# Second cross-attention reordered on all engines, with row products on ScalarE, low weights in sixteen pieces and constant key rows by one transfer

### Which function is being tuned?

```python
def _L0_forward(x, xf):                       # xf: ctx_2048, for both layers
    for n in (1, 2):                          # two cross-attentions, 16 heads of 128
        h = layer_norm(x) * ln_scale[n] + ln_offset[n]
        q, k, v = h @ wq[n] + bq[n], xf @ wk[n] + bk[n], xf @ wv[n] + bv[n]
        k, v = concat(k, bias_k[n]), concat(v, bias_v[n])     # one more key and value
        x = x + (softmax(q k^T / sqrt(128)) v) @ wo[n] + bo[n]
    h = layer_norm(x)
    return x + gelu(h @ w_fc1 + b_fc1) @ w_fc2 + b_fc2        # width 1024

def _L1_forward(x, latents, mask):            # x: ctx_2048, latents: result of the above
    h = concat(x, latents)                    # 320 keys, 16 heads of 16
    q, k, v = latents @ q_w + q_b, ...        # k, v from h @ kv_w + kv_b
    a = softmax(where(mask, q k^T / 16, -inf)) v
    y = rmsnorm(a @ out_w + out_b + latents) * postnorm_w
    return gelu(y @ w1 + b1) @ w2 + b2 + latents
```

### Which lines change?

Layer 1's lists are put in another order on TensorE, ScalarE, VectorE and GpSimd. The products `bvw` of groups 4 to 7 go from GpSimd to ScalarE, a head at a time. The 7 warm-up matmuls ahead of `E(4)` go; those around the first MLP's norm fall from 9 and 7 to 5 and 5. GpSimd waits for `hTl_done` before its row additions of group 5. It makes all low weights in 16 pieces of 256 columns, and VectorE makes none. The second MLP's high weights move into the first MLP's loop on ScalarE. The constant rows of the stacked keys come by one DMA in place of 8 copies on ScalarE. The stores into `vctx` and `stacker` are reordered.

```diff
-WARM_FOLD, WARM_LOGITS = 2, 7
-WARM_NORM, WARM_TURN = (9, 8), (7, 5)
+W_HIGH_AFTER = (2, 3, 4, 5)
+WARM_FOLD = 2
+WARM_NORM, WARM_TURN = (5, 8), 5
...
+        W_LOW = tuple(slice(i * D, (i + 1) * D) for i in range(2 * FC))
...                                                        # SyncE
             mlp_loads(1)
+            sp.wait_ge(sem("single_rows"), 3)
+            sp.wait_ge(sem("wkl_done"), G)
+            sp.wait_ge(sem("logit_mm"), G)
+            sp.dma_start(Kst[SINGLE].bitcast(F32), single[SINGLE].unsqueeze(1).broadcast_to([P - ROWS, PAIRS_1, 2, N1])
+                         ).then_inc(sem("kconst_in"), 16)
...                                                        # GpSimd
+            def low_weights(n, chunks):
+                for c in chunks:
+                    pool.wait_ge(sem("w_hi_done"), 4 * n + c // 4 + 1)
+                    nc.gpsimd.tensor_tensor(w_lo[n][:, W_LOW[c]], w_full[n][:, W_LOW[c]], w_hi[n][:, W_LOW[c]].bitcast(F32),
+                                            ALU.subtract).then_inc(sem(f"w_lo_done{n}"), 1)
...
-            row_constant(NG - 1); query_bias(NG)
+            row_constant(NG - 1); query_bias(NG); row_constant(NG)
             root(1)
-            query_bias(5); row_constant(4); row_constant(5); query_bias(6); query_bias(7); row_constant(6); row_constant(7)
-            low_weights(0, (0,))
+            query_bias(5)
+            pool.wait_ge(sem("hTl_done"), 2 * DC)
+            row_constant(5); query_bias(6); row_constant(6, (0, 1)); low_weights(0, range(4)); row_constant(6, (2, 3))
+            query_bias(7); row_constant(7); low_weights(0, range(4, 16))
             root(2)
...                                                        # TensorE
-            A(6)
-            pe.wait_ge(sem("sub_done"), NG)
-            keep_warm(WARM_LOGITS, LOG)
-            E(4); A(7); E(5); Tkv(6); C(5); Tkv(7); Bk(6); Ft(4); C(6); E(6); Bk(7); Gv(4); Ft(5); E(7)
-            Ft(6); C(7); Gv(5); Gv(6); Ft(7); R(1); Gv(7)
+            A(6); E(4); Tkv(6); C(5); E(5); Bk(6); Ft(4); A(7); E(6); Tkv(7); C(6); Bk(7); Ft(5); Gv(4); E(7)
+            Ft(6); C(7); Gv(5); R(1); Ft(7); Gv(6); Gv(7)
...
-                        pe.wait_ge(sem(f"w_lo_done{n}"), 1)
+                        pe.wait_ge(sem(f"w_lo_done{n}"), FC)
...
+                    pe.wait_ge(sem(f"w_lo_done{n}"), FC + f + 1)
...                                                        # ScalarE
+            def weighted_bias(g, heads):
+                if heads[0] == 0:
+                    w_in(act, g, "o")
+                    act.wait_ge(sem("rowc_done"), GH * (g - 1))
+                for h in heads:
+                    A_(bvw[:, g % 2, h], wring(g, "o")[:, h * D:(h + 1) * D], ACT.Copy,
+                       scale=const("biasv", g * GH + h, g * GH + h + 1)).then_inc(sem("bvw_done"), 1)
...
-            kv_out(6); exp(4); kv_out(7); vw_hi(5); exp(5); bqk_high(6); wk_hi(6); bqk_high(7); pt_hi(4); vw_hi(6); wk_hi(7); exp(6)
-            pt_hi(5); w_high(0, 0); pt_hi(6); exp(7); w_high(0, 1); vw_hi(7); pt_hi(7); w_high(0, 2); w_high(0, 3)
-            for part in range(len(W_PART)):
-                w_high(1, part)
+            turned_norm(1); weighted_bias(5, (0, 1)); kv_out(6); weighted_bias(5, (2, 3)); exp(4); vw_hi(5); bqk_high(6)
+            weighted_bias(6, (0, 1)); w_high(0, 0); wk_hi(6); exp(5); pt_hi(4); weighted_bias(6, (2, 3)); kv_out(7)
+            weighted_bias(7, (0, 1)); w_high(0, 1); vw_hi(6); bqk_high(7); exp(6); wk_hi(7); pt_hi(5); weighted_bias(7, (2, 3))
+            w_high(0, 2); pt_hi(6); exp(7); vw_hi(7); w_high(0, 3); pt_hi(7)
...
-                    if n == 0:
-                        act.wait_ge(sem("single_rows"), 3)
-                        A_(Kst[SINGLE, f], single[SINGLE], ACT.Copy).then_inc(sem("kconst_done"), 1)
+                    if n == 0 and f in W_HIGH_AFTER:
+                        w_high(1, W_HIGH_AFTER.index(f))
...                                                        # VectorE
-            maxima(4); less_max(4); sums(4); weights(4); maxima(5); kv_turned(6); less_max(5); kv_turned(7); vw_lo(5); sums(5)
-            wk_lo(6); weights(5); pt_lo(4); vw_lo(6); maxima(6); less_max(6); wk_lo(7); sums(6); weights(6)
-            pt_lo(5); maxima(7); less_max(7); pt_lo(6); sums(7); weights(7); vw_lo(7); pt_lo(7)
+            maxima(4); less_max(4); kv_turned(6); sums(4); weights(4); vw_lo(5); maxima(5); less_max(5); wk_lo(6); sums(5)
+            pt_lo(4); weights(5); maxima(6); kv_turned(7); less_max(6); vw_lo(6); sums(6); wk_lo(7); weights(6); pt_lo(5)
+            maxima(7); less_max(7); pt_lo(6); sums(7); weights(7); vw_lo(7); pt_lo(7)
...
-                if n == 0:
-                    low_weights(3)
...
-            low_weights(2)
             norm_stats(2)
```

More of the change, by code:

```diff
@@ L54 @@
 LN_EPS, RMS_EPS = 1e-5, 1e-6
-MASKED = -1e30
+MASKED = -2.0 ** 100
 PRODUCTS = [(0, 0), (0, 1), (1, 0)]
@@ L184, in build_program @@
         kT = sb("kT", [P, LAYERS * H, T1], c=part1)
-        vT = sb("vT", [P, LAYERS * H, T], c=part1)
+        vT = sb("vT", [P, NG * GH, T], c=part1)
         kv_raw = sb("kv_raw", [P, 2, 2 * GH * T], c=part1)
@@ L193, in build_program @@
         VW_lo = sb("VW_lo", [P, NG, PAIRS, D], F32R, c=part1)
-        bvw = sb("bvw", [P, GH, D], c=part1)
+        bvw = sb("bvw", [P, 2, GH, D], c=part1)
         rowc = sb("rowc", [P, LAYERS, D], c=part1)
@@ L292, in group_loads @@
                     if kind == "o":
-                        wait(sp, "bvw_done", g - SLOTS + 1)
+                        wait(sp, "bvw_done", GH * (g - SLOTS + 1))
                     sp.dma_start(wring(g, kind), a["wgroups"][g, KINDS.index(kind)]
@@ L312, in mlp_loads @@
                 sp.wait_ge(sem("kfold_mm"), SLOTS + n + 1)
-                sp.wait_ge(sem("bvw_done"), SLOTS + n + 1)
+                sp.wait_ge(sem("bvw_done"), GH * (SLOTS + n + 1))
                 sp.wait_ge(sem("vfold_mm"), SLOTS + n + 1)
@@ L368, in query_bias, with row_constant @@
                                         ).then_inc(sem("bqkl_done"), 1)
[L370 to L378, removed]
+            def row_constant(g, heads=range(GH)):
+                if g < NG:
+                    w_in(pool, g, "o")
+                    wait(pool, "rowc_done", GH * (g - 1))
+                    nc.gpsimd.tensor_tensor(bvw[:, g % 2], wring(g, "o").rearrange("p (h d) -> p h d", d=D),
+                                            const("biasv", g * GH, (g + 1) * GH).unsqueeze(2).broadcast_to([P, GH, D]), ALU.mult
+                                            ).then_inc(sem("bvw_done"), GH)
+                for h in heads:
+                    pool.wait_ge(sem("bvw_done"), GH * (g + 1) if g < NG else GH * g + h + 1)
                     wait(pool, "rowc_done", GH * g + h)
-                    nc.gpsimd.tensor_tensor(rowc[:, g // NG], rowc[:, g // NG], bvw[:, h], ALU.add
+                    nc.gpsimd.tensor_tensor(rowc[:, g // NG], rowc[:, g // NG], bvw[:, g % 2, h], ALU.add
                                             ).then_inc(sem("rowc_done"), 1)
@@ L391, in _ @@
                 query_bias(g); row_constant(g - 1)
-            row_constant(NG - 1); query_bias(NG)
+            row_constant(NG - 1); query_bias(NG); row_constant(NG)
             root(1)
-            query_bias(5); row_constant(4); row_constant(5); query_bias(6); query_bias(7); row_constant(6); row_constant(7)
-            low_weights(0, (0,))
+            query_bias(5)
+            pool.wait_ge(sem("hTl_done"), 2 * DC)
+            row_constant(5); query_bias(6); row_constant(6, (0, 1)); low_weights(0, range(4)); row_constant(6, (2, 3))
+            query_bias(7); row_constant(7); low_weights(0, range(4, 16))
             root(2)
+            pool.wait_ge(sem("hTl_done"), 3 * DC)
+            nc.gpsimd.memset(vctx[:], 0.0).then_inc(sem("vctx_ones"), 1)
+            pool.wait_ge(sem("vctx_ones"), 1)
+            for e in range(2):
+                nc.gpsimd.memset(vctx[e * T:(e + 1) * T, e::2, 1, :], 1.0).then_inc(sem("vctx_ones"), 1)
             pool.wait_ge(sem("av_mm"), G)
-            pool.wait_ge(sem("rstd_done"), LAYERS + 1)
             pool.wait_ge(sem("ident_done"), 1)
+            pool.wait_ge(sem("vctx_ones"), 3)
             for e in range(2):
@@ L413, in _ @@
             pool.wait_ge(sem("single_rows"), 3)
[L414 to L422, removed]
+            for kind in range(4):
+                nc.gpsimd.memset(stacker[:, kind].bitcast(F32), 0.0).then_inc(sem("stacker_zero"), 1)
+            pool.wait_ge(sem("stacker_zero"), 4)
             for j, halves in enumerate(PRODUCTS):
@@ L448, in _ @@
                         pool.wait_ge(sem(f"{name}1_lo"), 1)
-            low_weights(1, (0, 1))
+            low_weights(1, range(2 * FC))
             root(3)
@@ L520, in C @@
                         h = 2 * j + e
-                        ins = mm(ps[T * e:T * e + T, VWB, j * D:(j + 1) * D], vT[:, g * GH + h, :],
```

(27 more changed lines are left out.)

### Where does the old version spend its time?

One profiled execution on the slowest core, in us unless ns is written; L12 is line 12 of the kernel. 1 busy time (PEld: TensorE's weight loads), 2 busy tenths in 40 slices (PEclk: granted clock), 3 DMA queues, 4 the chain that ended last, 5 costly groups with the idle time before them and its releaser, 6 DMA issues. The chain is left out here.

```text
span 166.7 us, 3074 instructions; the slowest of 8 cores (165.7 to 166.7 us)
## 1 busy us (share of the span) xinstructions
PE 155.5 (93%) x1166; PEld 122.0 (73%) x1166; DVE 107.2 (64%) x209; ACT 80.6 (48%) x147; POOL 83.8 (50%) x97
## 2 busy tenths in 40 slices
PE   6899889999999999999798999979998999989993
PEld 2368568889797757789787479859986675746992
DVE  0451574766784687897997796556988865315841
ACT  3042423434252250382468679934888668363520
POOL 4140088969982399859979395043998000010000
PEclk9999999999999999999999999999999999999999
DMA  3899999999999507999500000000000000000001
GB/s 59 261 317 332 314 337 369 321 338 334 356 310 296 199 0 228 259 291 409 206 0 0 0 0 4 0 0 0 4 0 0 2 4 0 0 0 0 4 0 63
DMA packets 6641, 23.42 MB, mean 140 GB/s; under 512 B 739, under 2 KB 1763, under 8 KB 5988
## 3 DMA queue, kind: packets, MB, share of 16 engines
q1 hardware_dynamic: 6628, 23.24, 43.0%
HBM read 22.98 MB, written 0.26 MB: 139 GB/s over the span
## 5 line engine op out<-in xcount | busy, mean ns | idle before, releaser
L380 POOL TENSOR_TENSOR rowc<-rowc,bvw 128x256 f32<-128x256 f32 x32 | 24.9, 777 | 2.5
L346 POOL TENSOR_TENSOR rstd<-vareps,mhalf 128x2 f32<-128x2 f32 x4 | 2.8, 703 | 32.5 <-DVE vareps L1254 20.4
L456 PE MATMUL ps<-ring,ctxT 128*64 128x256 f32 x128 | 16.0, 387 | 0.9 <-DMA ring<-in_wgroups 0.9
L456 PE MATMUL ps<-warm 128*128 128x512 bf16 x54 | 15.4, 437 | 1.3 <-POOL warm L333 1.3
L456 PEld LDWEIGHTS ps<-kT,ring 128*128 128x128 f32 x128 | 14.9, 192 | 2.1 <-issue 2.1
L456 PE MATMUL ps<-kT,ring 128*128 128x65 f32 x128 | 15.4, 273 | 1.0 <-issue 0.8
L374 POOL TENSOR_TENSOR bvw<-ring,consts 128x1024 f32<-128x1024 f32 x8 | 16.1, 2009 | 0.4
L354 POOL TENSOR_TENSOR w_lo<-ring,w_hi 128x2048 fp32r<-128x2048 f32 x3 | 14.3, 4755 | 0.8 <-ACT w_hi L918 0.6
L1226 DVE TENSOR_REDUCE mx<-ps 128x2 f32<-128x640 f32 x16 | 13.0, 824 | 1.8 <-PE ps L456 1.4
L456 PEld LDWEIGHTS ps<-ring,ctxT 128*64 128x64 f32 x128 | 8.5, 136 | 5.9 <-issue 1.7
L456 PEld LDWEIGHTS ps<-warm 128*128 128x128 bf16 x54 | 5.7, 110 | 9.0 <-issue 4.2
(11 more groups left out here) (174 smaller groups left out, 428.0 us busy)
## 6 DMA issues: line engine op xcount, KB each, us to landing
ring<-in_wgroups SPq DMA_DIRECT2D x32, 512.0 KB, 15.2
ring<-in_wmlp SPq DMA_DIRECT2D x4, 1024.0 KB, 10.6
l1w<-in_l1w SPq DMA_DIRECT2D x1, 1024.0 KB, 14.4
rows_bc<-in_rows SPq DMA_DIRECT2D x4, 128.0 KB, 11.9
x_sb<-in_x SPq DMA_DIRECT2D x1, 256.0 KB, 4.3
out<-out_sb SPq DMA_DIRECT2D x2, 128.0 KB, 1.8
consts<-in_consts SPq DMA_DIRECT2D x1, 99.0 KB, 7.5
ctxT<-in_ctxT SPq DMA_DIRECT2D x1, 64.0 KB, 2.2
```

The source lines that it names most:

```text
L346: nc.gpsimd.tensor_tensor(rstd[:], vareps[:], mhalf[:].unsqueeze(1).broadcast_to([P, QT, 1]), ALU.pow).then_inc(sem("rstd_done"), 1)
L380: nc.gpsimd.tensor_tensor(rowc[:, g // NG], rowc[:, g // NG], bvw[:, h], ALU.add).then_inc(sem("rowc_done"), 1)
L456: return pe.matmul(o, w, r, start=start, stop=stop, **k)
```

### How fast was the old version?

| what | value |
|---|---|
| time, median of 3 runs | 168.73 us (168.17 to 172.0) |
| profiled execution: its time, its span on core 0 | 168.59 us, 166.7 us |
| busy on core 0 | TensorE 155.5, VectorE 107.2, ScalarE 80.6, GpSimd 83.8 us |
| granted TensorE clock, 54 to 122 us | 1.00 in every stretch asked for |
| GpSimd L380, `rowc` from `rowc` and `bvw`, 128x256 | 32 of mean 777 ns |
| GpSimd L374, `bvw`, 128x1024 | 8 of mean 2009 ns |
| GpSimd L354, `w_lo`, 128x2048 | 3 of mean 4755 ns |
| ScalarE L961, `Kst` from `single`, 32x640 | 8 of mean 736 ns |
| share of the chain that ended last: L354, L961, L956 | 6%, 3%, 2% |

### What happened to the run time?

Change in run time: -2.3%.

| | before | after |
|---|---|---|
| time, median | 169.07 us (4 runs, 168.17 to 172.0) | 164.95 us (4 runs, 164.6 to 165.12) |
| ratio after to before | | 0.9766 (95% interval 0.9738 to 0.9793) |
| span of the profiled execution | 166.7 us (core 0) | 162.9 us (core 7) |
| busy: TensorE, VectorE, ScalarE, GpSimd | 155.5, 107.2, 80.6, 83.8 us | 152.0, 99.7, 80.1, 83.6 us |
| granted TensorE clock by core | 0.997 to 1.000 | 0.998 to 1.000 |

The time fell by 4.1 us. The run of 172.0 us before was in a slower state; the ratio leaves it out, and without it the median before is 168.73 us and the fall 3.8. The next lines answer to the earlier trace rows: the timeline of VectorE and GpSimd after the change (start us, duration us, instruction, idle before it and what ended it). `rstd` is the root: GpSimd's reciprocal root of the norm's variance, which `z_sb`, the normed rows on VectorE, waits for.

The account below looks back on a forecast made before the run. Up to 93 us TensorE's list was taken to bound the second cross-attention, with two soft places. Gains of 2.6 + 0.9 + 0.3 = 3.8 us, less 0.5 for GpSimd's tight list, gave 165.4 us, range 163.0 to 168.6.

Parts of the forecast that it names:

- The direction: Whole kernel: faster by over 2% given 0.48, within 2% 0.43, slower 0.09.
- the second cross-attention: Up to the norm's statistics: they begin near 90.2 us instead of 92.77, counted as 2.6 us won.
- GpSimd's list: Ahead of the root: the list becomes tight, twelve low-weight pieces making 9.4 us; 0.5 us taken back.
- the first MLP: First MLP loop: `Kst` copies leave, four weight copies of about 1.05 us enter; 0.9 us won.
- The entry: Second cross-attention's start: GpSimd holds back, so the normed rows' split and `E(4)` come about 1.3 us earlier.
- The order: Near the second cross-attention's end: the new list brings `A(7)` and `E(7)` in steadier order, another 1 us.
- VectorE's weight piece: Before the norm's statistics: without VectorE's 2.98 us `w_lo` piece they follow the last values, perhaps 0.3 us sooner.
- Fewer warm-up matmuls around the norm: Around the first MLP's norm: fewer warm-up matmuls win 0.3 us.
- The slower side: GpSimd before the root: row products wait for late `pt_hi(5)`, root near 97 us, kernel 170.8 us; slower 0.09.

### Why the forecast time was right, and its sum only half

The forecast was 165.4 us and the time 164.95. The direction, the place (the second cross-attention) and GpSimd's list as the danger were right. That the time was met within 0.5 us is in part luck: the second cross-attention won 4.2 us where 2.6 were forecast, and the first MLP lost 0.4 where 0.9 were to be won.

**The main cause** of the 4.1 us is the second cross-attention: the norm behind it begins its statistics at 88.58 us in place of 92.77. Three pieces add up to these 4.19 us. The entry, up to the softmax maxima of its first group (group 4), won 1.95 us: with only the seven warm-up matmuls put back the kernel took 166.31 us, 1.36 more. The new order of the lists won 1.20 us, up to the maxima of its last group (group 7): with only the old order put back that stretch grew by 1.54 us. And 1.04 us were won behind it, because no low-weight piece of VectorE, drawn out by one on GpSimd, stands ahead of the statistics any more; this third part is read from the traces, as no run put the two side by side again. All of it stands on the move of the row products to ScalarE: with them back on GpSimd the kernel took 168.91 us, as long as before. That move did not win time by itself that we could show; it made room on GpSimd, which now makes all low weights. Without it GpSimd's list, not TensorE's, ends last.

- **The entry, 1.3 us forecast, 1.95 us in the trace.** The forecast said that the logits of group 4 wait for VectorE's split of the normed rows, that seven warm-up matmuls merely fill this wait, and that GpSimd's new wait would free the split. The first half fits the traces: the logits began 0.05 us behind the split's second cast (62.75 us) before, and at 61.07 us after, when that cast had ended at 61.01. The matmuls had to go as well: put back, they cost 1.36 us. The last step was wrong. Without GpSimd's new wait the casts stayed at 0.28 us (0.81 to 0.96 before) and the kernel took 165.11 us, since GpSimd had nothing to do until ScalarE's products came at 61.03 us. The moved products are enough to free the casts. The wait is enough too: with the products back on GpSimd and the wait kept they also took 0.28 us.
- **The order, 1 us forecast: about right.** Between the maxima of groups 4 and 7 it won 1.20 us, and 1.54 came back with the old order. What the forecast did not see is how the order hangs together with GpSimd's list, now full. With the old order the whole kernel took 167.6 us, 2.65 more, of which 1.40 lie between the statistics and the normed rows: GpSimd waited 3.49 us for the keys of group 6 and then started the root (its reciprocal root of the variance) 1.3 us after its input was there. The kernel before did not pay these 1.40 us, as its GpSimd was idle there, so it is chance that 2.65 and 1.36 come to nearly the whole fall.
- **VectorE's weight piece, 0.3 us forecast: mis-sized.** The stretch from the last maxima to the statistics shortened by 1.04 us. Before, the statistics began 1.4 us behind the last value matmul (91.37 us), held by the piece of 2.98 us. But with VectorE making half of the weights again the kernel took 165.18 us: the piece then took 1.22 us and ended 0.65 us before the values. So not the work but its place had held the statistics: its high weights came so late, at 89.87 us, that it met GpSimd's own piece, which ran to 91.77. In 1.22 us it would have been done at 91.09, even then. ScalarE's new list has the weights ten microseconds sooner.
- **The first MLP, 0.9 us forecast: the step that failed.** "ScalarE's chain of gelu and 736 ns `Kst` copies set the pace. The copies leave." They left, and the MLP went from 12.37 to 12.73 us. The change also delayed GpSimd's constant stores, from the MLP's start to its casts of the gelu outputs: VectorE stood 0.60 us for one store and lost 1.65 us in one cast beside the others (1.94 us for 0.29). With the stores moved out, and nothing else, the MLP took 11.32 us and the kernel 163.32. So the price of the copies was read rightly (1.05 us); the forecast overlooked what took their place.
- **Fewer warm-up matmuls around the norm, 0.3 us forecast.** From the statistics to the MLP's first matmul 0.44 us were won. Before, a cast of 0.74 us (0.29 after) ended there at the same time as the matmuls, so which of the two won is open.
- **GpSimd's list, 0.5 us taken back.** It ended at 88.8 us and waited 1.06 us for the root's input, so it cost nothing, but with no room to spare. The slower side named in the forecast was this list ending late, set off by row products that ScalarE makes late; that did not happen. With three products of 1.9 us back on GpSimd in this stretch the list did end late, and the root began 1.3 us after its input was there. The forecast had no word for the other way in which a late GpSimd costs time: its late query bias of group 7 held up ScalarE and VectorE before that, for 2.21 us.

### What carries over to other kernels?

Follow every engine's list to the next point where all meet, not only the busiest one: here the old order costs 1.54 us on TensorE's side and another 1.40 through GpSimd, whose last item is the root that everybody waits for, and only because that list had become full. When work leaves the critical engine, look at what the change puts in its neighbourhood: stores of constants that came 2 to 3 us later in the MLP cost it 1.41 us, more than the copies that left had cost. And try parts one at a time: two of this change's parts (the wait on GpSimd, the weights off VectorE) were worth nothing that could be measured.

### What did the runs show of the hardware?

A cast of VectorE can stand still for as long as GpSimd stores. After the change four stores of 512 columns ran from 96.97 to 98.91 us, and a cast listed from 97.11 us ended at 99.05: 1.94 us in place of 0.29. The kernel before shows both outcomes (timelines of VectorE and GpSimd).

```profile
97.03 0.74 DVE L1114 CAST hT_hi<-hT 128x256 fp32r<-128x256 f32 x1
...
98.15 0.28 DVE L1114 CAST hT_hi<-hT 128x256 fp32r<-128x256 f32 x1
...
97.10 0.53 POOL L414 MEMSET vctx<- 128x512 f32 x1
...
98.22 1.97 POOL L421 MEMSET stacker<- 128x2048 f32 x1
```

The cast from 98.15 us, just ahead of one store of 2,048 columns, kept its 0.28 us. The cast from 97.03 us, as little ahead of a store of 0.53 us, took 0.74; a copy on GpSimd had ended only at 97.05, so it may have been waiting already. The subtraction `hT_lo` from 98.47 us, beside the long store, kept its 0.42 us. Beside a GpSimd instruction that reads it is otherwise: `pn`, 0.69 us alone, took 2.42 beside a row product of 1.90 us. The Trainium skill, "SBUF — State Buffer", section "Who interferes with whom", says that casts can take the ports that VectorE shares with GpSimd, that an instruction with two inputs in SBUF contends only with a GpSimd instruction that reads, and that "Issue order, not op shape, decides who blocks." The traces agree with the first two; with the third the cast from 98.15 us agrees, and the one from 97.03 us does not by its start alone. What was not expected is how long: the cast waited for all the stores of the row, though they are four instructions, whereas `pn` of group 7 beside twelve low-weight pieces of 0.73 us lost only 0.52 us (1.21 for 0.69). Why the stores let nothing between them was not tried.
